# Two graph layers on one core: the messages' high half on ScalarE, the norms' negative mean on GpSimd

### What does this kernel compute?

```python
h = max(layernorm(x), 0)
q, k, v = split_heads(h @ Wq.T + bq), ...          # 8 heads of 32
scores = where(adj == 0, -inf, q k^T / sqrt(32))
x = x + (softmax(scores) v) @ Wo.T + bo
h = max(layernorm(x), 0)
mi, mj = h @ W[:, :256].T, h @ W[:, 256:].T        # mj: the messages
x = x + deg[:, None] * (mi + b) + adj @ mj
```

### What does the change do?

ScalarE writes the high half of the messages from the side bank, ahead of its two copies to `m32`. The low half, which read a copy that the high half had waited for, now waits for the copy itself. GpSimd forms the negative mean directly behind the deviation, in two operations of one column each. VectorE does neither.

```diff
         def message_lo(eng, r, tile):
             copy = m32[:, r.plan.copies.index(("m", tile)) % 2, :]
             eng.wait_ge(*r.count("msghi", r.plan.messages(tile)))
+            eng.wait_ge(*r.count("m32", r.plan.messages(tile)))
...
                     act.wait_ge(s_degscaled, 1)
+                nc.scalar.copy(msg16[:, tile, 0, :], bank[:, D:2 * D]).then_inc(r.sems["msghi"], 1)
                 nc.scalar.activation(m32[:, use % 2, 0:D], bank[:, 0:D], ACT.Copy, scale=deg_scaled[:, tile:tile + 1])
                 nc.scalar.copy(m32[:, use % 2, D:2 * D], bank[:, D:2 * D]).then_inc(r.sems["m32"], 1)
...
-            def negative_mean(r, order):
-                at = slice(2 * order, 2 * order + 2)
-                dve.wait_ge(*r.count("rstd", order + 1))
-                nc.vector.scalar_tensor_tensor(out=neg_mean[:, at], in0=mean_var[:, at, 0], scalar=-1.0,
-                                               in1=rstd[:, at], op0=ALU.mult, op1=ALU.mult).then_inc(r.sems["negmean"], 1)
...
-            def message_hi(r, tile):
-                dve.wait_ge(*r.count("m32", r.plan.messages(tile)))
-                copy = m32[:, r.plan.copies.index(("m", tile)) % 2, :]
-                nc.vector.tensor_copy(msg16[:, tile, 0, :], copy[:, D:2 * D]).then_inc(r.sems["msghi"], 1)
...
-                for order, _ in r.plan.norms_at(s, -5):
-                    negative_mean(r, order)
...
-                for tile in r.plan.piece_at(s, "m", 1):
-                    message_hi(r, tile)
-                    if not r.plan.own:
+                if not r.plan.own:
+                    for tile in r.plan.piece_at(s, "m", 1):
                         message_lo(dve, r, tile)
...
                 nc.gpsimd.tensor_tensor(rstd[:, at], var_eps[:, at], minus_half[:, :], ALU.pow).then_inc(r.sems["rstd"], 1)
+                pool.wait_ge(*r.count("rstd", order + 1))
+                for i in range(2 * order, 2 * order + 2):
+                    op = nc.gpsimd.tensor_scalar(neg_mean[:, i:i + 1], mean_var[:, i, 0:1], -1.0, rstd[:, i:i + 1], ALU.mult,
+                                                 ALU.mult)
+                op.then_inc(r.sems["negmean"], 1)
```

### Where does the old version spend its time?

One profiled execution on the slowest core, in us unless ns is written; L12 is line 12 of the kernel. 1 busy time (PEld: TensorE's weight loads), 2 busy tenths in 40 slices (PEclk: granted clock), 3 DMA queues, 4 the chain that ended last, 5 costly groups with the idle time before them and its releaser, 6 DMA issues.

```text
span 1369.2 us, 33847 instructions
## 1 busy us (share of the span) xinstructions
PE 1259.2 (92%) x11846; PEld 859.4 (63%) x11846; DVE 1179.3 (86%) x2836; ACT 1126.4 (82%) x2170; POOL 831.7 (61%) x1200
## 2 busy tenths in 40 slices
PE   3589998999989999999999999899999999899996
PEld 2445665577656775577755776567765777566664
DVE  5589989988899889988899988998899898887973
ACT  3388988988889888988888888798888888897863
POOL 1035566766677656866668666776667666584463
PEclk9889999999999999999999999999999999999999
DMA  6656756657656765667656565566755666652332
GB/s 223 176 124 149 148 147 123 138 130 164 129 127 135 147 156 127 131 138 159 147 117 140 128 162 125 141 126 154 151 134 128 140 147 147 127 133 63 79 77 55
DMA packets 467848, 184.52 MB, mean 135 GB/s; under 512 B 361568, under 2 KB 458208, under 8 KB 467680
## 3 DMA queue, kind: packets, MB, share of 16 engines
q1 hardware_dynamic: 467680, 182.36, 58.6%
HBM read 64.82 MB, written 33.55 MB: 72 GB/s over the span
## 4 chain that ended last, share of the span: by engine, by line
PE 66%; DVE 11%; issue 9%; ACT 7%; DMA 3%; POOL 2%; SPq 1%; DVEq 0%; ACTq 0%; POOLq 0%
PE t_ps L661 18%; PE s_ps L650 12%; PE o_ps L683 11%; PE side_ps L796 8%; PE side_ps L736 5%; PE side_ps L775 4%; PE side_ps L747 3%; PE o_ps L689 3%; ACT probs L853 3%; DVE probs L1032 2%; DVE probs L1048 2%; PE side_ps L762 2%; ACT probs_t L859 1%; DMA h_t<-h 1%; DVE probs_t L1039 1%
## 5 line engine op out<-in xcount | busy, mean ns | idle before, releaser
L1032 DVE CUSTOM_DVE_ANT_0 probs<-s_ps,mask_add 128x1024 f32<-128x1024 f32 x504 | 614.6, 1220 | 116.1 <-PE s_ps L650 111.8
L853 ACT ACTIVATE probs<-probs,neg_max 128x1024 f32<-128x1024 f32 x504 | 581.0, 1153 | 120.4 <-DVE neg_max L1032 117.4
L1210 POOL TENSOR_TENSOR probs<-probs 128x256 f16<-128x256 f32 x504 | 348.0, 690 | 394.8 <-DVE probs L1048 394.8
L661 PE MATMUL t_ps<-ident,probs 128*128 128x128 f32 x3024 | 427.8, 276 | 43.2 <-ACT probs_t L859 27.8
L661 PEld LDWEIGHTS t_ps<-ident,probs 128*128 128x128 f32 x3024 | 353.2, 141 | 181.0 <-issue 70.4
L859 ACT COPY probs_t<-t_ps 128x512 f32<-128x512 f32 x512 | 295.7, 578 | 49.2 <-PE t_ps L661 41.2
L650 PE MATMUL s_ps<-k_op,q_op 128*128 128x512 f16 x1024 | 308.0, 383 | 9.2 <-DMA k_op<-qk_next 8.7
L683 PE MATMUL o_ps<-probs_t,v_op 128*32 128x256 f32 x3072 | 208.7, 390 | 5.0 <-DVE o L1061 4.9
L1039 DVE COPY probs_t<-t_ps 128x256 f32<-128x256 f32 x512 | 210.9, 412 | 1.7 <-PE t_ps L661 1.5
L1048 DVE CAST probs<-probs 128x256 f16<-128x256 f32 x504 | 175.3, 348 | 0.2 <-ACT probs L853 0.2
L650 PEld LDWEIGHTS s_ps<-k_op,q_op 128*128 128x128 f16 x1024 | 87.2, 98 | 97.2 <-DVE neg_max L1032 41.3
(11 more groups left out here) (89 smaller groups left out, 1342.3 us busy)
## 6 DMA issues: line engine op xcount, KB each, us to landing
x_in<-in_x SPq DMA_DIRECT2D x64, 256.0 KB, 3.1
qk_next<-qk SPq DMA_DIRECT2D x32, 256.0 KB, 2.6
probs_t<-probs SPq DMA_TRANSPOSE x512, 2.4
qk_other<-qk SPq DMA_DIRECT2D x32, 256.0 KB, 2.5
out<-base SPq DMA_DIRECT2D x32, 256.0 KB, 2.4
v_next<-m SPq DMA_DIRECT2D x24, 256.0 KB, 2.4
v_op<-v_next SPq DMA_DIRECT2D x16, 384.0 KB, 3.7
probs_t<-in_adj SPq DMA_DIRECT2D x8, 512.0 KB, 10.2
```

The costliest lines, as they stand in the source:

```text
L661: mm = pe.transpose(t_ps[:, half, P * j:P * j + P], probs_of(u)[:, P * k:P * k + P], ident32[:, :])
L853: nc.scalar.activation(at, at, ACT.Exp, bias=neg_max[:, u:u + 1], scale=-1.0, accum_out=row_sum[:, u:u + 1]).then_inc(r.sems["exp"], 1)
L1032: nc.vector.tensor_tensor_reduce(out=probs_of(u), in0=s_ps[:, u % 2, :], in1=mask_add[:, 2 * qb + qt, :], scale=-1.0, scalar=3e38, op0=ALU ...
L1210: nc.gpsimd.tensor_tensor(probs16[:, u % 4, 1, :], probs_of(u)[:, KT * P:N], probs16[:, u % 4, 0, :], ALU.subtract).then_inc(r.sems["plo"], 1)
```

### How long did it take before?

| what | value |
|---|---|
| time, median of 3 runs | 1372.37 us (1371.8 to 1378.41) |
| the profiled execution: time, span | 1370.94 us, 1369.2 us |
| busy: TensorE, VectorE | 1259.2 us (92%), 1179.3 us (86%) |
| busy: ScalarE, GpSimd | 1126.4 us (82%), 831.7 us (61%) |
| granted TensorE clock, mean | 0.987 |
| chain that ended last: PE, DVE, issue, ACT | 66%, 11%, 9%, 7% |
| GpSimd, variance plus epsilon, mean of one | 211 ns |
| GpSimd, power that gives the deviation's inverse, mean of one | 719 ns |

### What did the forecast say?

TensorE, busy 1259.2 of 1369.2 us, was taken to set the pace, so only its idle 110 us counted. Norms 12 and cast 10, less 10 for ScalarE's copy, gave 12 us, 10 kept: 1362 us, range 1349 to 1375.

### Faster or slower?

The kernel now needs 0.54% less time.

With the change the kernel takes 1367.07 us (median of 7 runs, 1364.24 to 1369.06), against 1374.06 us before (7 runs, 1371.8 to 1378.41). The ratio is 0.9946 with a 95% interval of 0.9929 to 0.9962: about 7.4 us faster, inside the forecast range and 5 us short of the forecast 1362.

The account below looks back on a forecast made before the run.

Parts of the forecast that it names:

- The norms: Negative mean leaves VectorE at 64 norms: 60% of 20 us operation and idle time counted, 12 us off.
- the step that the forecast had read: Around a tail norm: VectorE idle 0.60 us, negative mean 0.62 us, TensorE's transposes then waiting 1.22 us for VectorE's copy.
- The cast taken off VectorE: Message steps: casting the high half and idle before it cost VectorE 28 us; 35% counted, 10 us off.
- ScalarE's copy: Message steps: new copy of about 0.36 us, 64 times, 23 us, near ScalarE's transpose copy; 45% counted, 10 us added.
- The sum: Whole kernel: 22 us gained less 10 us for ScalarE, 12 us off, of which 10 kept: 1362 us.
- The strongest way to a slower kernel: Every message step: TensorE waits for ScalarE, all 23 us on the path, only the norms' 12 us return: 1383 us.
- GpSimd: GpSimd, 61% busy, does its small operations before the relu needs them; the norm may even be ready sooner.

### Why the prediction held, and which of its terms were off

The main cause of the 7.4 us is that VectorE no longer forms the negative mean: with that part of the change alone the kernel took 1361.93 us, 11.9 us less than before. Most of it sits in one step of each round, that of the first tail norm (a layer norm of the second layer). There VectorE had stood 0.60 us for GpSimd's deviation and then spent 0.62 us on the negative mean, and without it the step is 1.24 us shorter, 8.6 us over the seven rounds of the profiled execution. ScalarE's additional copy gave part of it back: with two copies a message in place of three (leaving out the copy from which the messages' low half is formed) the changed kernel took 1360.8 us in place of 1367.07, 6.2 us less by the ratios.

- **The norms, forecast 12 us: the mechanism was right in one step, and the size came out partly by luck.** The forecast took 60% of the 20 us that VectorE spent on the negative mean and on waiting before it, spread over all 64 norms; 11.9 us were measured. The mechanism, VectorE waiting 0.60 us and TensorE 1.22 us behind it, held in the step that the forecast had read: the interval between masks fell there by 3.64 - 2.40 = 1.24 us, 8.6 us over seven rounds. Leaving the operation on VectorE but one step later took off 7.3 us. At the other norms of these rounds the operation took about 0.15 us without a wait, and its removal gave little. The remainder came from what the forecast did not have: in four of the seven rounds of the profile before, TensorE's clock was at its lower level three steps later (4.3 us), and in the changed kernel's profile it was not.
- **The cast taken off VectorE, forecast 10 us: the step that failed.** The cast was priced at 35% of its 28 us. With it gone and only two copies a message on ScalarE, as before, the kernel was only 1.6 us faster than with it (1360.8 against 1361.93 us), which the intervals do not tell from zero. TensorE's wait for VectorE's transposed copies was 11.4 us with the cast and 11.4 us when only the message part was changed. The trace before had hinted at it: behind the cast, VectorE still waited 0.22 us for scores, so the next mask would have begun no sooner without it.
- **ScalarE's copy, forecast 10 of its 23 us on the path: right in kind, 6.2 measured.** Its length was right, 364 ns. It delays the copy that frees the transposes' bank, and TensorE's wait for that copy rose from 27.8 to 33.3 us.
- **The sum.** The forecast let cast and copy cancel, 10 against 10. In truth almost nothing from the cast stood against the copy's 6.2, and the message part costs the whole change 4.5 us (0.9946 against 0.9913, intervals that just overlap); alone it changed nothing that can be measured (1.0006). Hence 1367 us, not 1362; the forecast also started from 1372.37 us, and the larger set of runs has 1374.06.
- **The strongest way to a slower kernel, 1383 us:** ScalarE did become what TensorE waits for in message steps, but with a quarter of the 23 us.
- **GpSimd:** 36.1 us more work there did no harm that the trace shows; in the step looked at, the negative mean was there 1.85 us before its reader began. Its cost by itself was not isolated.

### What carries over to other kernels?

An operation is worth taking off an engine where the bottleneck waits for that engine next, not where the engine is merely busy: 13 us of small operations with a wait in them gave 11.9 us, and 26 us of casts gave 1.6, which cannot be told from nothing. In the changed kernels the first figure includes clock that TensorE did not lose, so before a step's gain is put down to an operation, compare the granted clock in that step, round by round. An operation that waits for another engine, in an engine that runs its program in order, holds back all behind it, so move it to the engine that makes its input, or a step later. Before moving work to another engine, look whether the bottleneck waits for that one in the same stretch.

### What did the runs show of the hardware?

**VectorE's operation was stretched by GpSimd's.** The negative mean took 153 ns in the median, but 0.62 us at the first tail norm of each of seven rounds (in one of them at 700.31). There the timeline of the kernel before has, on GpSimd:

```profile
700.24 0.67 POOL L1210 TENSOR_TENSOR probs<-probs 128x256 f16<-128x256 f32 x1
```

It ended at 700.91, and the negative mean, begun at 700.31, ended at 700.93. That fits what the Trainium skill says in "SBUF — State Buffer", section "Who interferes with whom": a VectorE instruction with two SBUF inputs and a GpSimd instruction that reads SBUF share a port, and the later one waits for the earlier. In the trace before, the seven long ones of the 64 are the only ones that began while a GpSimd operation ran, and each ended 15 to 20 ns after it. Moved one step later on VectorE, the operation took 0.15 us in that step of the round, and 0.35 to 0.68 us in two others where a GpSimd operation ran.

**TensorE's clock.** At step 6 (counted from 0) of four of its seven full rounds the kernel before ran at the lower level (0.50, 1.2 GHz), which cost 4.3 us in its profile; the kernel after did not. At the end it is the other way round. The four kernels in which the negative mean was moved (the whole change, the norm part alone, the whole change with two copies a message, the operation one step later on VectorE) show a lower granted clock after the last round; the kernel before and that with the message part alone do not. Of the kernel after, two stretches of the end (us, busy time of each engine with instructions, granted clock, DMA share, GB/s):

```profile
1329.00:1334.00 5.00, 2.28 (x6) 0.89 (x7) 2.66 (x7) 1.49 (x3) 2.94 (x8) 0.50 0.28 52
...
1344.00:1349.00 5.00, 5.00 (x19) 2.25 (x18) 0.76 (x2) 2.23 (x7) 0.96 (x1) 0.57 0.00 0
```

Of the kernel before, a stretch that answers to the first:

```profile
1336.00:1341.00 5.00, 2.50 (x12) 1.08 (x12) 2.55 (x9) 2.48 (x6) 1.57 (x3) 1.00 0.28 52
```

Six message matmuls took 2.74 us in the first of them, where the kernel before took 1.47:

```profile
1331.72 2.74 PE L776 MATMUL side_ps<-w,h_t 128*128 128x512 f16 x6 [3.28 <-DMA h_t<-h]
```

From the last mask to the end the profiled executions took 52.7 us after (1314.27 to 1367.0) and 48.1 before (1321.13 to 1369.2). So the kernel after loses 4.6 us at the end, about what the kernel before loses to its clock in the middle, and both profiles have the same mean granted clock, 0.987. Their spans differ by 2.2 us only. Over all timed runs the mean was 0.983 to 0.988 before (14 runs) and 0.986 to 0.990 after (7 runs). At the end TensorE had stood 3.28 us just before, but 3.51 us in the kernel before, where the clock stayed. The Trainium skill ("TensorE: Matmul & The Clock Gate", section "What's actually happening") says that an idle TensorE falls to the lower level, and that the place of a change of level varies from run to run. The two levels agree with the rows. Why it fell in one kernel and not in the other, at either place, these rows do not tell, and each kernel has one profile only.
